# Loading and preparing the small feed-forward matrices two units later, through the banks of the scores

### What does this kernel compute?

```python
# x: 1024 tokens x 512; A: 4 x 16 x 512; B: 4 x 512 x 16; Wr: 4 x 512
flat   = layernorm(x)
logits = flat @ Wr.T
gates  = softmax(top2(logits))
mid    = einsum('tf,erf->ter', flat, A)
delta  = sum_e gates * einsum('ter,eor->teo', mid, B) * 4.0
out    = x + delta
```

### Which lines change?

The six loads of the small matrices are issued later in SyncE's stream, after the keys of stage 1 have been stored, and land in another part of memory (rows 6 and 7 of `k_rot`). VectorE centres after the probabilities of unit 1 are turned. TensorE transposes in unit 2, between the query projections and the output tiles, into the banks SC in place of TR. ScalarE copies at the end of its unit 2. VectorE makes the rest of B after it has turned the probabilities of unit 2. The wait that guarded TR before the first turned scores is gone; TensorE waits for the copy and the split before unit 3, whose scores write SC.

```diff
@@ -106,7 +106,8 @@
         RING = [*WO, *QK]
         CTX_T = [*TR, *QK, *WO, *TR]
         W_T = [*TR, *WO]
-        SMALL_T = TR
+        SMALL_T = SC
+        SMALL_UNIT = 2
         LAST_OUT = RING
 
 
@@ -150,8 +151,6 @@
         wq_raw, wo_raw = raw[:, 0:CH, :], raw[:, CH:2 * CH, :]
         norm1, norm2 = raw[:, 0:2, :], raw[:, CH:CH + 2, :]
         bias_bc = raw[:, CH + 2, :]
-        b_rows = raw[:, CH + 2, 0:CH * ER].rearrange("p (c r) -> p c r", c=CH)
-        ar_rows = raw[0:ER + EXPERTS, CH + 3, :]
 
 
         q_mem = sb("q_mem", [P, GROUP * UTOK])
@@ -163,6 +162,8 @@
         w_rows = k_rot[:, 4:6, :].rearrange("p a (b n) -> p (a b) n", n=E)
         m_rows = k_rot[:, 6:8, :].rearrange("p a (b n) -> p (a b) n", n=E)
         k_now = k_rot[:, 0, :]
+        b_rows = k_rot[:, 6, 0:CH * ER].rearrange("p (c r) -> p c r", c=CH)
+        ar_rows = k_rot[0:ER + EXPERTS, 7, 0:E]
         q_rot = (q_mem[:, :].rearrange("p (b h q) -> p b h q", b=UB, h=GROUP),
                  k_rot[:, 1:3, :].rearrange("p a (b h q) -> p (a b) h q", h=GROUP, q=S))
         ffn = k_rot[:, 1:5, :].rearrange("p a (b n) -> p (a b) n", n=E)
@@ -484,12 +485,6 @@
                 keep_k(p, d_kept[0])
             sp.wait_ge(tr_filled, TR_SETUP + 4 * (PAIRS - 1) + 2)
             load_wq(0)
-            sp.wait_ge(biased, TILES)
-            sp.dma_start(ar_rows[0:ER, :], lora_a.rearrange("e r k -> (e r) k")).then_inc(d_small, 16)
-            sp.dma_start(ar_rows[ER:ER + EXPERTS, :], w_router).then_inc(d_small, 16)
-            for c in range(CH):
-                sp.dma_start(b_rows[:, c, :].rearrange("p (e r) -> p e r", e=EXPERTS),
-                             lora_b[:, c * P:(c + 1) * P, :].rearrange("e p r -> p e r")).then_inc(d_small, 16)
             def store_late_v(v):
                 p = PAIRS - 1
                 sp.wait_ge(v_copied, 4 * p + v + 1)
@@ -533,6 +528,11 @@
             load_wo(0, 1)
             for n in range(2):
                 sp.wait_ge(d_kept[n], (48, 16)[n])
+            sp.dma_start(ar_rows[0:ER, :], lora_a.rearrange("e r k -> (e r) k")).then_inc(d_small, 16)
+            sp.dma_start(ar_rows[ER:ER + EXPERTS, :], w_router).then_inc(d_small, 16)
+            for c in range(CH):
+                sp.dma_start(b_rows[:, c, :].rearrange("p (e r) -> p e r", e=EXPERTS),
+                             lora_b[:, c * P:(c + 1) * P, :].rearrange("e p r -> p e r")).then_inc(d_small, 16)
             move_k(1)
             sp.wait_ge(wq_split, 2 * CH)
             load_wq(2)
@@ -626,7 +626,7 @@
 
                 pe.wait_ge(a_step, 3)
                 pe.wait_ge(d_small, 16 * (2 + CH))
-                pe.wait_ge(tr_dve, TR_SETUP + 4 * PAIRS)
+                pe.wait_ge(s_turned, 2 * SMALL_UNIT + 2)
                 for c in range(CH):
                     m = pe.transpose(SMALL_T[0][:, c * P:c * P + ER + EXPERTS], ar_rows[:, c * P:(c + 1) * P],
                                      con[0:ER + EXPERTS, 0:ER + EXPERTS])
@@ -802,6 +802,8 @@
                 times_v(g_out, u - 1, 1 - t, tiles_out=0 if first else 2)
                 for h in range(GROUP):
                     next_q(u, t, h, new_wq)
+                if u == SMALL_UNIT:
+                    transpose_small()
                 for i in range(UTILES):
                     output_tile(g_out, u - 1, 1 - t, i)
 
@@ -813,7 +815,7 @@
                 if h == 2:
                     transpose_norm(PAIRS - 1, 1)
                 project_q(0, 0, h, new_wq=0)
-            transpose_small()
+            pe.wait_ge(tr_dve, TR_SETUP + 4 * PAIRS)
             second_q(0)
             scores(0, 0)
             for h in range(1, GROUP):
@@ -905,6 +907,8 @@
             unit(1, 1, 0, new_wq=CH, first=True)
             pe.wait_ge(d_k, 16)
             unit(2, 0, 0)
+            pe.wait_ge(small_copied, 1)
+            pe.wait_ge(b_split, 2)
             unit(3, 1, 1, new_wq=2 * CH)
             pe.wait_ge(d_k, 32)
             scores(4, 0)
@@ -1192,6 +1196,8 @@
                     round_weight(1, FIRST_FAST)
                     round_weight(2, FIRST_FAST)
                 swap_q(u + 1, 1 - t, 3)
+                if u == SMALL_UNIT:
+                    small_weights()
 
             round_wq(0)
             swap_halves((QK_K + 4 * (PAIRS - 1), 2), QK[0])
@@ -1201,7 +1207,6 @@
             second_norm_hi(PAIRS - 1)
             swap_q(0, 0, 2)
             swap_q(0, 0, 3)
-            small_weights()
             swap_q(1, 1, 0)
             move_max(0, 0)
             swap_q(1, 1, 1)
@@ -1590,12 +1595,14 @@
             second_norm_stats(PAIRS - 1)
             second_norm_apply(PAIRS - 1)
 
-            dve.wait_ge(d_small, 16 * (2 + CH))
-            dve.bn_stats(a_stats[:, :], ar_rows).then_inc(a_step, 1)
-            dve.wait_ge(a_step, 1)
-            dve.bn_aggr(a_mean[:, :], a_stats[:, :]).then_inc(a_step, 1)
-            dve.wait_ge(a_step, 2)
-            dve.tensor_scalar(ar_rows, ar_rows, a_mean[:, 0:1], None, ALU.subtract).then_inc(a_step, 1)
+            def centre_small():
+
+                dve.wait_ge(d_small, 16 * (2 + CH))
+                dve.bn_stats(a_stats[:, :], ar_rows).then_inc(a_step, 1)
+                dve.wait_ge(a_step, 1)
+                dve.bn_aggr(a_mean[:, :], a_stats[:, :]).then_inc(a_step, 1)
+                dve.wait_ge(a_step, 2)
+                dve.tensor_scalar(ar_rows, ar_rows, a_mean[:, 0:1], None, ALU.subtract).then_inc(a_step, 1)
 
             def by_block(a):
                 return a.rearrange("p (n k) -> p n k", k=BLK)
@@ -1608,8 +1615,6 @@
                     dve.wait_ge(o_lo, 4 * u)
                 else:
                     dve.wait_ge(tr_dve, TR_SETUP + 4 * PAIRS)
-                    dve.wait_ge(small_copied, 1)
-                    dve.wait_ge(b_split, 2)
                 dve.wait_ge(scores_ready, 2 * u + j + 1)
                 dve.transpose(TR[j][:, :], SC[j][:, :]).then_inc(s_turned, 1)
 
@@ -1835,6 +1840,12 @@
                 add_output(u - 1, 1 - t, 1, ring(t, 1))
                 turn_probs(u, 0)
                 turn_probs(u, 1)
+                if u == SMALL_UNIT - 1:
+                    centre_small()
+                if u == SMALL_UNIT:
+                    dve.wait_ge(b_hi_done, 1)
+                    for rows in (slice(0, ER), slice(ER, P)):
+                        lo_part(b_low_twice[rows, :], SMALL_T[1][0:ER, :], b_twice[0:ER, :]).then_inc(b_split, 1)
                 if u == 4:
                     add_c11(FIRST_FAST, 0)
                     add_c11(FIRST_FAST, 1)
@@ -1850,9 +1861,6 @@
                     second_norm_lo(PAIRS - 1)
                 q_cos(0, 0, h)
                 q_add(0, h)
-            dve.wait_ge(b_hi_done, 1)
-            for rows in (slice(0, ER), slice(ER, P)):
-                lo_part(b_low_twice[rows, :], SMALL_T[1][0:ER, :], b_twice[0:ER, :]).then_inc(b_split, 1)
             first_unit()
             unit(1, 1)
             unit(2, 0)
```

### What does the profiler show before the change?

One profiled execution on the slowest core, in us unless ns is written; L12 is line 12 of the kernel. 1 busy time (PEld: TensorE's weight loads), 2 busy tenths in 40 slices (PEclk: granted clock), 3 DMA queues, 4 the chain that ended last, 5 costly groups with the idle time before them and its releaser, 6 DMA issues.

```text
span 579.5 us, 8920 instructions
## 1 busy us (share of the span) xinstructions
PE 555.7 (96%) x2918; PEld 450.1 (78%) x2918; DVE 459.6 (79%) x795; ACT 293.0 (51%) x594; POOL 331.8 (57%) x253
## 2 busy tenths in 40 slices
PE   5998999999989999999999999999999999996996
PEld 4987889887777787877787787877878787784784
DVE  4787684867887888886797987988889797798965
ACT  5452342435467246537555674664667466354503
POOL 0163423216257969788967768586685957335023
PEclk9999999999999999999999999999999999999998
DMA  8850606071516002210321051032113102110003
GB/s 298 298 158 19 200 2 217 0 200 39 181 42 214 12 26 96 86 36 1 110 74 36 1 181 36 0 109 72 36 29 152 36 1 61 50 37 0 2 1 145
DMA packets 30038, 47.71 MB, mean 82 GB/s; under 512 B 5877, under 2 KB 14325, under 8 KB 30009
## 3 DMA queue, kind: packets, MB, share of 16 engines
q1 hardware_dynamic: 30008, 47.34, 24.5%
HBM read 36.85 MB, written 10.49 MB: 82 GB/s over the span
## 4 chain that ended last, share of the span: by engine, by line
PE 71%; DVE 13%; ACT 5%; POOL 4%; issue 4%; DMA 2%; SPq 0%; DVEq 0%; ACTq 0%
PE bank L564 20%; PE bank L565 19%; PE bank L566 19%; PE bank L762 4%; PE bank L779 4%; DVE rope_tmp L1394 2%; PE bank L570 2%; ACT rope_tmp L1008 2%; POOL rope_tmp L2051 2%; DMA raw<-in_L_xattn_Wq 1%; PE bank L950 1%; POOL wide_lo L1991 1%; DVE late L1394 1%; DVE mid_lo L1394 1%; POOL turned L2057 1%
## 5 line engine op out<-in xcount | busy, mean ns | idle before, releaser
L2051 POOL TENSOR_TENSOR rope_tmp<-rope_tmp,sinT 128x512 f32<-128x512 f32 x64 | 84.0, 1316 | 83.8 <-ACT rope_tmp L1008 83.8
L564 PE MATMUL bank<-wide_hi,mid_hi 128*128 128x512 f32 x320 | 125.9, 393 | 0.3 <-DVE mid_lo L1394 0.3
L566 PE MATMUL bank<-wide_hi,mid_lo 128*128 128x512 f32 x320 | 124.9, 390 | 0.0
L565 PE MATMUL bank<-wide_lo,mid_hi 128*128 128x512 f32 x320 | 124.8, 390 | 0.0
L1991 POOL TENSOR_TENSOR wide_lo<-raw,wide_hi 128x512 fp32r<-128x512 f32 x64 | 87.6, 1392 | 16.5 <-ACT wide_hi L1008 16.0
L1008 ACT ACTIVATE rope_tmp<-bank 64x512 f32<-64x512 f32 x100 | 59.3, 593 | 62.0 <-PE bank L566 46.0
L564 PEld LDWEIGHTS bank<-wide_hi,mid_hi 128*128 128x128 f32 x320 | 60.1, 188 | 15.6 <-issue 1.8
L566 PEld LDWEIGHTS bank<-wide_hi,mid_lo 128*128 128x128 f32 x320 | 60.1, 188 | 12.7
L565 PEld LDWEIGHTS bank<-wide_lo,mid_hi 128*128 128x128 f32 x320 | 60.1, 188 | 12.0
L1008 ACT ACTIVATE mid_hi<-bank 128x512 fp32r<-128x512 f32 x64 | 33.0, 603 | 71.2 <-PE bank L779 71.2
L1394 DVE TENSOR_TENSOR mid_lo<-bank,mid_hi 128x512 fp32r<-128x512 f32 x64 | 40.1, 683 | 32.5 <-ACT mid_hi L1008 32.5
(11 more groups left out here) (168 smaller groups left out, 1184.8 us busy)
## 6 DMA issues: line engine op xcount, KB each, us to landing
raw<-in_L_xattn_Wq SPq DMA_DIRECT2D x8, 1024.0 KB, 5.6
raw<-in_L_xattn_Wo SPq DMA_DIRECT2D x16, 512.0 KB, 4.0
k_scratch<-k_rot SPq DMA_DIRECT2D x4, 1024.0 KB, 5.4
v_now<-v_scratch SPq DMA_DIRECT2D x8, 512.0 KB, 3.3
v_scratch<-turned SPq DMA_DIRECT2D x14, 256.0 KB, 2.4
k_rot<-k_scratch SPq DMA_DIRECT2D x7, 512.0 KB, 6.0
raw<-in_ctx SPq DMA_DIRECT2D x8, 256.0 KB, 4.8
q_mem<-in_L_xattn_Wv SPq DMA_DIRECT2D x4, 512.0 KB, 6.6
```

The lines of the kernel that those rows point to most:

```text
L564: pe.matmul(dst, lhs[0], rhs[0], start=first, stop=False, skip_group_check=goes_on)
L565: pe.matmul(dst, lhs[0], rhs[1], start=False, stop=False, skip_group_check=goes_on)
L566: return pe.matmul(dst, lhs[1], rhs[0], start=False, stop=last, skip_group_check=goes_on)
L2051: pool.tensor_tensor(swapped[:, b, :], swapped[:, b, :], sinT[:, t * UTOK:(t + 1) * UTOK], ALU.mult).then_inc(rope_sin, 1)
```

### How long did it take before?

| | |
|---|---|
| time, median of 3 runs | 583.22 us (579.03 to 583.60) |
| the profiled execution's own time | 581.26 us |
| its span | 579.5 us |
| PE busy | 555.7 us (96%) |
| DVE busy | 459.6 us (79%) |
| POOL busy | 331.8 us (57%) |
| ACT busy | 293.0 us (51%) |
| granted TensorE clock | 0.997 |
| largest shares of the chain that ended last | PE 71%, DVE 13%, ACT 5%, POOL 4%, issue 4% |

### Did it help?

Change in run time: +0.65%.

The changed kernel takes 586.28 us (median of 20 runs, 583.85 to 587.77) against 582.91 us of the kernel before (20 runs, 579.03 to 584.58). The ratio is 1.0065, with a 95% interval of 1.0051 to 1.0078: slower by 3.8 us (0.0065 x 583), between 3.0 and 4.5 us. The two medians lie 3.4 us apart.

What follows compares the result with a forecast made beforehand. The prediction took TensorE to set the pace where the change acts; 583.2 - 0.3 (unit 0) + 2.8 (unit 2) = 585.7 us, range 581.5 to 588.5, with chance 0.80 of staying within 1%.

Steps and rivals of the forecast that it cites:

- both terms of the sum: Unit 0 gains about 0.3 us; unit 2 delays the scores of unit 3 by some 2.8 us.
- its larger term: Unit 2: the scores of unit 3 start some 2.8 us later than before.
- The wait for the split: Unit 2: split of B follows VectorE's turned probabilities, ends near 226.0; scores of unit 3 start some 2.8 us later.
- The centring after unit 1's turn should be hidden.: VectorE after unit 1's turned probabilities: the centring placed there was given no cost in the sum.
- The gain in unit 0: Without the split in unit 0, the first turn of the scores starts only some 0.3 us earlier: gain about 0.3 us.
- The scores of unit 0: Unit 0: scores waited 0.2 us for rotated queries, so about 1.1 us of leaving transposes only lengthen that wait.
- The transposes in unit 2: TensorE in unit 2: 1.1 us of transposes lie inside the 2.8 us delay of unit 3's scores.
- The way to a not slower time: Units 0 to 2: waits of 1.8 and 0.2 us vanish, split costs only 1.1 us of transposes: 582.3 us.

### Why was the prediction nearly right, and which of its steps was not?

The time, 586.28 us, lies within 581.5 to 588.5, close to the forecast 585.7, and the change is slower but within 1%. The loss was somewhat larger than forecast (3.8 us against 2.5), and both terms of the sum were too small: 1.6 us too little loss in unit 2 and 0.5 us too little gain in unit 0. That the two misses partly cancel, so that the time came out closer than its larger term, is luck.

The main cause of the slowdown is the place of two small pieces of work in VectorE's stream. TensorE may not write the scores of unit 3 until VectorE has made the rest of B out of the same banks, and in that stream the split stands behind the turned probabilities. TensorE stood still for 2.65 us and started 0.1 us after the split's end. With the split alone moved ahead of the last rotation of unit 2, that wait was gone, the unit (from its scores to those of the next) was 2.77 us shorter, and the time fell from 1.0065 to 0.9999 (0.9980 to 1.0018) of the kernel before. With the centring moved as well it was 0.9987 (0.9970 to 1.0005).

- The wait for the split: forecast 2.8 us for unit 2, transposes included. With the centring taken out of the way, and the split left where the change puts it, unit 2 was 28.70 us long against 25.80 before, 2.9 us more. This step held. The forecast counted 1.3 us for the split itself; with the 1.39 us that it took in unit 0 before, the same sum gives 2.9 us (224.64 + 1.39 - 223.13).
- The step that failed: "The centring after unit 1's turn should be hidden." It held VectorE for 3.1 us (195.49 to 198.58). TensorE waited 0.9 us for the residual adds behind it, and VectorE's stream came 1.5 us later to the split. With the centring alone moved forward unit 2 was 1.52 us shorter, and the kernel took 1.0042 (1.0025 to 1.0059) of the time of before. VectorE had only 1.42 us of idling after that place, and the centring took 3.1 us there where it had taken 1.8 before (143.41 to 145.21): its subtraction took 2.20 us, against 0.87 us before and 0.48 us where it was moved to. What GpSimd did meanwhile differs in the three. In the changed kernel sums of two parts run on it:

```profile
195.94 4.89 POOL L2071 TENSOR_TENSOR k_rot<-xnT_hi,xnT_lo 128x1024 f32<-128x1024 f32 x2
```

  Two such sums, about 2.4 us each, cover the subtraction that VectorE began at 196.38; it ended at 198.58, shortly after the first sum (198.29). Before, a GpSimd product of 1.28 us began at 143.64, 0.70 us ahead of the subtraction:

```profile
143.64 1.28 POOL L2051 TENSOR_TENSOR rope_tmp<-rope_tmp,sinT 128x512 f32<-128x512 f32 x1 [0.43 <-ACT rope_tmp L1008]
144.34 0.87 DVE L1598 TENSOR_SCALAR raw<-raw,a_mean 68x512 f32<-68x512 f32 x1
```

  In the moved place GpSimd stood idle from 182.6 to 185.56. The Trainium skill, page "SBUF — State Buffer", section "SBUF: two separate sides", says that a GpSimd instruction and a VectorE instruction in a two-port mode (or with two inputs in SBUF, where GpSimd reads SBUF) share a pair of ports: whichever starts first holds it for the whole instruction, and the other is fully blocked. The three durations agree with that. That GpSimd is the reason is argued from them, not shown: no run changed GpSimd's work alone.
- The gain in unit 0: forecast 0.3 us, measured 0.81 (17.87 to 17.06 us), and 17.06 or 17.07 in the kernels with one or both pieces moved. The turn of the first scores came 0.25 us earlier after the scores' start (1.21 us instead of 1.46), as forecast. VectorE in unit 0 of the changed kernel, from the timeline:

```profile
152.28 0.73 DVE L1619 STREAM_TRANSPOSE bank<-bank 128x512 f32<-128x512 f32 x1 [1.26 <-PE bank L762]
...
157.08 0.17 DVE L1399 TENSOR_TENSOR row_max<-half_max,other_max 128x16 f32<-128x16 f32 x1
157.28 0.69 DVE L1399 TENSOR_TENSOR turned<-bank,row_max 128x512 f32<-128x512 f32 x1
```

  The rest came by luck of timing: the join of the row maxima at 157.08 took 0.17 us, where the same instruction before took 1.26 us, starting at 159.40 just behind a GpSimd product of 1.29 us:

```profile
159.35 1.29 POOL L2051 TENSOR_TENSOR rope_tmp<-rope_tmp,sinT 128x512 f32<-128x512 f32 x1 [3.63 <-ACT rope_tmp L1008]
159.40 1.26 DVE L1394 TENSOR_TENSOR row_max<-half_max,other_max 128x16 f32<-128x16 f32 x1
```

  Now GpSimd's product starts at 157.28, after the join. The rotation that follows in VectorE's stream took 1.23 us in place of 0.68, so about half of the 1.09 us is left. That this is the rest of the gain is read from two traces, not tested by itself.
- The scores of unit 0: forecast to have waited 0.2 us for the rotated queries, so that the transposes that leave only lengthen this wait. The wait was misread: it stands ahead of the scores of unit 4 (249.18). In unit 0 the queries were ready at 153.08 (152.39 + 0.69) and TensorE went on at 153.14 without a listed wait, though its weight load for the scores had waited 0.43 us for them. The step held all the same: without the transposes TensorE waits 0.73 us for the queries there, and the scores start no earlier after the last normalisation of stage 1 (11.65 us against 11.66).
- The transposes in unit 2: forecast to lie inside the wait for the split. They did. With both pieces moved, what is left of unit 2's loss is 0.70 us, which is what they take (0.69 us on the chain that ended last, 212.06 to 212.75; forecast 1.1), and the 0.81 us gained in unit 0 make up for it.
- The way to a not slower time (the waits of 1.8 and 0.2 us vanish, the split costs only its transposes) did not come about by itself: of 1.8 us 1.0 stayed, the 0.2 us were not in these units, and the split was late. With both pieces moved, something close to it did.
- The granted clock fell to its lower level between 525 and 535 us in the profiled execution of the changed kernel (mean 0.66) and not in that of the kernel before (1.00). This was not foreseen, but it is not the cause of the loss: among runs with the same granted clock of 0.990 over the span, the kernel before took 582.39 to 582.67 us, the changed kernel 586.29 to 587.77, and the one with both pieces moved 581.80 to 582.83.

### What carries over to other kernels?

Work taken off one wait still has to stand somewhere in an in-order stream, and a bank that is read there passes its reader's lateness on to the next writer: ask what is ahead of the reader in its own stream, not only how long it takes. A free slot is where the engine idles for a reason outside its own stream, as ahead of the last rotation here, where 1.4 us of work cost nothing. Behind the turned probabilities there was none: TensorE soon waited for the split itself, and for the residual adds that the centring had pushed back. Read the duration of moved work off its new neighbours as well: the same subtraction took 0.48 us with GpSimd idle, and 0.87 and 2.20 us with GpSimd at work beside it.

### What did the runs show of the hardware that was not expected?

A wait of TensorE that VectorE ended 0.1 us before can stand in the view of waits as "issue", without a releaser (2.65 us in the changed kernel, 2.13 us with the centring moved); moving the supposed releaser showed it.

The time of one and the same kernel varies, in part with TensorE's granted clock: over 26 runs of the kernel before it was 0.988 to 0.997 and the time 584.38 to 579.53 us. In the profiled runs it fell to the lower level at or behind a wait of 3.4 us ahead of a product near 527 us, in four of five kernels (mean 0.66 or 0.83 from 525 to 535 us); in the fifth, the kernel before, it stayed at full speed through the same wait of 3.42 us until after 565 us.
